# Graph attention on eight cores: adjacency and context fetched in 512 KB transfers, and the order of the start and of VectorE's work changed

## What was changed

The host lays the adjacency out by block (128 partitions x 4 KB, contiguous) instead of by piece (8 KB for each partition), and the context by pairs of blocks. Each piece and each context chunk is fetched as two transfers of 512 KB, each with its own semaphore, and ScalarE's masks and VectorE's dot products wait for their own half only. The small weight vector is loaded from ScalarE's queue, so that W is first in SyncE's. In the first chunk TensorE does high and low parts block by block and takes up the second half of the groups for two blocks before the last block's first half; the second row words are prepared sooner. In the loop two of VectorE's four `low` operations go behind the next chunk's dot products and clip. In the last chunk the halves of masks and words are interleaved. The left dot products write to a buffer of their own.

```diff
+        ljunk = sb("left_dot_products", [P, 4, CIN])
-                sp.dma_start(cring[:, c % NCB, :, :], ctx_in[c]).then_inc(s_ctx[c % NCB], 16)
+                for h in range(2):
+                    sp.dma_start(cring[:, c % NCB, h * HALF:(h + 1) * HALF, :], ctx_in[c, h]).then_inc(s_ctx[c % NCB][h],
+                                                                                                    16)
...
-                if a == NP - 1:
-                    for s in range(PB):
-                        sp.dma_start(ring[:, a % NAB, s, :], adj[a][:, s, :]).then_inc(s_adjl[s], 16)
-                    return
-                sp.dma_start(ring[:, a % NAB, :, :], adj[a]).then_inc(s_adj[a % NAB], 16)
+                for s in range(PB):
+                    sp.dma_start(ring[:, a % NAB, s, :], adj[a, s]).then_inc(s_adj[a % NAB][s], 16)
...
-            sp.dma_start(wsmall[:, :], w_small[:, :]).then_inc(s_wc, 16)
             sp.dma_start(W[:, :, :], w_common.rearrange("(p h) k -> p h k", p=P)).then_inc(s_w, 16)
...
-            for pair in range(CB // 2):
-                for jb in (2 * pair, 2 * pair + 1):
-                    x_high_ready(jb)
-                    pe.wait_ge(s_half, jb + 1)
-                    high_half(jb, range(GB))
-                    if jb == CB - 2:
-                        repeat_rows(1)
-                for jb in (2 * pair, 2 * pair + 1):
-                    low_half(jb, range(GB))
+            for jb in range(HALF):
+                x_high_ready(jb)
+                pe.wait_ge(s_half, jb + 1)
+                high_half(jb, range(GB))
+                low_half(jb, range(GB))
+            repeat_rows(1)
+            x_high_ready(HALF)
+            pe.wait_ge(s_half, HALF + 1)
+            high_half(HALF, range(GB))
             pe.wait_ge(s_arow, 4)
-            for jb in range(CB):
+            for jb in range(HALF):
                 pe.wait_ge(s_word, jb + 1)
                 block(jb, range(GB, G)).then_inc(s_mm, 1)
+            x_high_ready(CB - 1)
+            pe.wait_ge(s_half, CB)
+            high_half(CB - 1, range(GB))
+            for jb in range(HALF, CB):
+                pe.wait_ge(s_word, jb + 1)
+                high_half(jb, range(GB, G))
+                low_half(jb, range(G)).then_inc(s_mm, 1)
...
+            act.dma_start(wsmall[:, :], w_small[:, :]).then_inc(s_wc, 16)
...
             def keep(a):
-                act.wait_ge(s_adj[a % NAB], 16 * (a // NAB + 1))
                 for jb in (PB * a, PB * a + 1):
+                    act.wait_ge(s_adj[a % NAB][jb % PB], 16 * (a // NAB + 1))
                     nc.scalar.activation(piece(jb), piece(jb), ACT.Relu, scale=KEEP).then_inc(s_keep, 1)
...
             for c in range(1, NCH - 1):
                 pack(c)
                 words(c * CB)
                 low(c, (0, 1))
                 words(c * CB + 1)
-                low(c, (2, 3))
                 words(c * CB + 2)
                 words(c * CB + 3)
-                if c + 1 < NCH:
-                    right_dots(c + 1)
-                    clip(c + 1)
+                right_dots(c + 1)
+                clip(c + 1)
+                low(c, (2, 3))
+                within(c + 1)
...
-        cols = in_core_order(rows.T, k).reshape(NCH, P, CB // PB, PB, M).transpose(0, 2, 1, 3, 4)
+        cols = in_core_order(rows.T, k).reshape(NCH, P, CB // PB, PB, M).transpose(0, 2, 3, 1, 4)
...
-            "adj": np.ascontiguousarray(cols).reshape(NP, P, PB, M),
-            "ctx": in_core_order(ctx, k).reshape(NCH, P, CB, CIN),
+            "adj": np.ascontiguousarray(cols).reshape(NP, PB, P, M),
+            "ctx": np.ascontiguousarray(in_core_order(ctx, k).reshape(NCH, P, 2, CB // 2, CIN).transpose(0, 2, 1, 3, 4)),
```

More of the change, by code:

```diff
@@ L40, in build @@
     NCH, _, _, D = x.shape
-    CIN = ctx_in.shape[3]
+    CIN = ctx_in.shape[4]
     HID = w_common.shape[0]
     HB = HID // P
+    HALF = CB // 2
     NP = adj.shape[0]
@@ L140, in build @@
         s_wc = sem("weight_vectors_and_biases_in")
-        s_ctx = [sem(f"context_in{k}") for k in range(NCB)]
+        s_ctx = [[sem(f"context_in{k}_half{h}") for h in range(2)] for k in range(NCB)]
         s_x = [sem(f"x_in{k}") for k in range(NXB)]
         s_xown = [sem(f"own_x_in{k}") for k in range(OWN)]
-        s_adj = [sem(f"adjacency_in{k}") for k in range(NAB)]
+        s_adj = [[sem(f"adjacency_in{k}_block{s}") for s in range(PB)] for k in range(NAB)]
         s_const = sem("constants_ready")
@@ L170, in build @@
         s_wordl = sem("last_words_of_first_groups_ready")
-        s_adjl = [sem(f"last_adjacency_in{k}") for k in range(PB)]
         s_half = sem("first_words_of_first_groups_ready")
@@ L280, in _ @@
                         sp.wait_ge(g_p1, a - 1)
-                    sp.dma_start(slot[a % 2], adj[a].rearrange("p s i -> p (s i)")).then_inc(g_adj[a % 2], 16)
+                    for s in range(PB):
+                        sp.dma_start(slot[a % 2][:, s * M:(s + 1) * M], adj[a, s]).then_inc(g_adj[a % 2], 16)
                 for c in range(NCH):
@@ L484, in keep @@
             def keep(a):
-                act.wait_ge(s_adj[a % NAB], 16 * (a // NAB + 1))
                 for jb in (PB * a, PB * a + 1):
+                    act.wait_ge(s_adj[a % NAB][jb % PB], 16 * (a // NAB + 1))
                     nc.scalar.activation(piece(jb), piece(jb), ACT.Relu, scale=KEEP).then_inc(s_keep, 1)
             def keep_block(jb):
-                act.wait_ge(s_adj[jb // PB], 16)
+                act.wait_ge(s_adj[jb // PB][jb % PB], 16)
                 nc.scalar.activation(piece(jb), piece(jb), ACT.Relu, scale=KEEP).then_inc(s_keep0, 1)
@@ L494, in keep_last @@
                 a, s = divmod(jb, PB)
[L495 to L498, removed]
+                if h == 0:
+                    act.wait_ge(s_adj[a % NAB][s], 16 * (a // NAB + 1))
                 w = piece(jb)[:, h * BANK:(h + 1) * BANK]
@@ L564, in _ @@
             keep_block(0)
-            keep_block(1)
             exponentials(0)
             row_words_low(0)
-            high(0)
+            high(0, (0,))
+            keep_block(1)
+            high(0, (1, 2, 3))
+            row_exponentials(1)
             keep_block(2)
+            row_words_high(1)
+            row_words_low(1)
             keep_block(3)
-            row_exponentials(1)
-            row_words_low(1)
-            row_words_high(1)
             squares(1)
@@ L584, in _ @@
                     keep(PPC * c + 1)
+            high(NCH - 1, (0, 1))
             keep_last(JB - 4, 0)
-            high(NCH - 1, (0,))
+            high(NCH - 1, (2,))
             keep_last(JB - 3, 0)
-            high(NCH - 1, (1, 2))
+            high(NCH - 1, (3,))
+            keep_last(JB - 4, 1)
             keep_last(JB - 2, 0)
-            high(NCH - 1, (3,))
+            keep_last(JB - 3, 1)
             keep_last(JB - 1, 0)
-            for jb in range(JB - CB, JB):
-                keep_last(jb, 1)
+            keep_last(JB - 2, 1)
+            keep_last(JB - 1, 1)
             finish(0)
@@ L623, in _, with dot, left_dots @@
             nc.vector.tensor_copy(ident16[:, :], ident[:, :]).then_inc(s_id, 1)
[L624 to L629, removed]
+            def dot(junk, source, v, target, done):
+                nc.vector.scalar_tensor_tensor(out=junk, in0=source, scalar=1.0, in1=v, op0=ALU.mult,
                                                op1=ALU.mult, accum_out=target).then_inc(done, 1)
-            def left_dots(c):
-                dve.wait_ge(s_ctx[c], 16)
-                for s in range(CB):
+            def left_dots(c, blocks=range(CB)):
+                for s in blocks:
+                    dve.wait_ge(s_ctx[c][s // HALF], 16)
                     g = c * CB + s
-                    dot(cring[:, c, s, :], ps[:, 6, 0:CIN], l8[:, g:g + 1], s_ldot)
+                    if g >= 4:
+                        dve.wait_ge(s_ldot, g - 3)
+                    dot(ljunk[:, g % 4, :], cring[:, c, s, :], ps[:, 6, 0:CIN], l8[:, g:g + 1], s_ldot)
             def right_dots(c, blocks=range(CB)):
-                dve.wait_ge(s_ctx[c % NCB], 16 * (c // NCB + 1))
                 for s in blocks:
+                    dve.wait_ge(s_ctx[c % NCB][s // HALF], 16 * (c // NCB + 1))
                     jb = c * CB + s
@@ L643, in right_dots @@
                         dve.wait_ge(s_dot, jb - CB + 1)
-                    dot(cring[:, c % NCB, s, :], vr[:, :], r[:, jb:jb + 1], s_dot)
+                    dot(djunk[:, jb % 4, :], cring[:, c % NCB, s, :], vr[:, :], r[:, jb:jb + 1], s_dot)
             def clip(c):
@@ L649, in clip, with within @@
                 nc.vector.tensor_scalar(rc[:, cols], r[:, cols], -REACH, REACH, ALU.max, ALU.min).then_inc(s_rc, 1)
+            def within(c):
                 dve.wait_ge(s_sq, 2 * (c + 1))
@@ L734, in _ @@
             dve.wait_ge(s_v, 1)
-            left_dots(0)
+            left_dots(0, range(HALF))
+            left_dots(0, range(HALF, CB))
             left_terms(0)
```

(34 more changed lines are left out.)

## The program it belongs to

```python
# x (8192, 256), adj (8192, 8192) of 0 and 1, context (8192, 512), W_common (256, 512)
in_fts = context @ W_common.T
left = in_fts @ w_left + b_left
right = in_fts @ w_right + b_right
logits = left[:, None] + right[None, :]
logits = jnp.where(logits >= 0, logits, 0.2 * logits)
logits = jnp.where(adj <= 0.0, -jnp.inf, logits)
coefs = jax.nn.softmax(logits, axis=-1)
x = layernorm(x + relu(coefs @ x))
```

## Where the time went without the edit

| | before |
|---|---|
| time, median of 3 runs | 207.72 us (206.77 to 208.49) |
| the profiled execution's own time | 206.51 us |
| its span on the slowest core (core 5) | 204.7 us |
| TensorE matmul busy | 180.2 us (88%) |
| VectorE busy | 175.0 us (85%) |
| ScalarE busy | 124.6 us (61%) |
| DMA | 60.63 MB, mean 296 GB/s |
| TensorE clock granted, mean of the core | 0.990 |

### Profiler output for the unedited kernel

How to read it: one execution, slowest core, us unless ns; L and a number is a source line. 1 busy time by engine, 2 the same in 40 slices (tenths; PEclk the granted TensorE clock), 3 DMA queues, 4 the chain that set the end, 5 groups by cost and what they waited for, 6 DMA issues and landing times.

```text
span 204.7 us, 4303 instructions; the slowest of 8 cores (202.6 to 204.7 us)
## 1 busy us (share of the span) xinstructions
PE 180.2 (88%) x1578; PEld 154.1 (75%) x1578; DVE 175.0 (85%) x464; ACT 124.6 (61%) x251; POOL 7.3 (4%) x22
## 2 busy tenths in 40 slices
PE   0667489999999999999999999998999899999920
PEld 0324378888888888888888888886888687888810
DVE  2089999989898989898989798987989697999870
ACT  2047487293948575766575675839493766567480
POOL 2000000000000000000000000000000000000470
PEclk9999999999999999999999999999999999999996
DMA  5999999999999999999999999999999999950033
GB/s 87 289 335 308 363 319 335 354 338 344 335 346 315 352 330 354 320 315 319 318 359 343 343 331 343 335 339 331 353 327 344 323 352 295 327 207 2 3 112 104
DMA packets 10393, 60.63 MB, mean 296 GB/s; under 512 B 1280, under 2 KB 1536, under 8 KB 4352
## 3 DMA queue, kind: packets, MB, share of 16 engines
q1 hardware_dynamic: 10368, 60.30, 88.6%
HBM read 59.25 MB, written 1.05 MB: 295 GB/s over the span
## 4 chain that ended last, share of the span: by engine, by line
DVE 37%; DMA 34%; PE 10%; ACT 7%; issue 7%; SPq 2%; POOLq 0%; POOL 0%; DVEq 0%
DMA adjacency_words<-in_adj 30%; DVE adjacency_words L691 14%; DVE dot_products L629 12%; ACT adjacency_words L487 5%; DMA context_ring<-in_ctx 4%; DVE x_pairs L683 4%; PE accumulators L364 4%; PE accumulators L365 3%; PE accumulators L368 3%; DVE adjacency_words L730 2%; SPq L238 1%; DVE row_statistics L813 1%; DVE right_clipped L649 1%; ACT x_pairs L514 1%; ACT rows_out L533 1%
## 5 line engine op out<-in xcount | busy, mean ns | idle before, releaser
L364 PE MATMUL accumulators<-x_pairs,adjacency_words 128*128 128x257 f16 x512 | 117.2, 273 | 6.0 <-DVE adjacency_words L730 2.4
L365 PE MATMUL accumulators<-x_pairs,adjacency_words 128*128 128x257 f16 x512 | 117.2, 273 | 0.0
L691 DVE SCALAR_TENSOR_TENSOR adjacency_words<-row_words,column_words,adjacency_words 128x1024 f32<-128x1024 f32 x56 | 70.5, 1279 | 8.4 <-ACT adjacency_words L487 8.4
L368 PE MATMUL accumulators<-x_pairs,adjacency_words 128*128 128x257 f16 x512 | 70.2, 273 | 0.0
L364 PEld LDWEIGHTS accumulators<-x_pairs,adjacency_words 128*128 128x128 f16 x512 | 50.1, 98 | 14.4 <-issue 4.6
L487 ACT ACTIVATE adjacency_words<-adjacency_words 128x1024 f32<-128x1024 f32 x56 | 55.9, 1045 | 3.4 <-DMA adjacency_words<-in_adj 3.3
L368 PEld LDWEIGHTS accumulators<-x_pairs,adjacency_words 128*128 128x128 f16 x512 | 50.1, 98 | 6.2
L365 PEld LDWEIGHTS accumulators<-x_pairs,adjacency_words 128*128 128x128 f16 x512 | 50.1, 98 | 6.1
L629 DVE SCALAR_TENSOR_TENSOR dot_products<-context_ring,v_right 128x512 f32<-128x512 f32 x64 | 40.5, 684 | 0.0
L524 ACT ACTIVATE squares<-x_ring 128x512 f32<-128x512 f32 x28 | 17.4, 622 | 20.4 <-DMA x_ring<-in_x 20.3
L683 DVE SCALAR_TENSOR_TENSOR x_pairs<-x_ring,x_factors_scaled,x_pairs 128x256 f16<-128x256 f32 x56 | 24.7, 481 | 0.0
(11 more groups left out here) (66 smaller groups left out, 86.8 us busy)
## 6 DMA issues: line engine op xcount, KB each, us to landing
adjacency_words<-in_adj SPq DMA_DIRECT2D x31, 1024.0 KB, 30.7
context_ring<-in_ctx SPq DMA_DIRECT2D x16, 1024.0 KB, 30.2
x_ring<-in_x SPq DMA_DIRECT2D x14, 512.0 KB, 29.5
own_x<-in_x SPq DMA_DIRECT2D x2, 512.0 KB, 13.9
adjacency_words<-in_adj SPq DMA_DIRECT2D x2, 512.0 KB, 29.2
out_rows<-rows_out SPq DMA_DIRECT2D x3, 256.0 KB, 3.2
w_common_rows<-in_w_common SPq DMA_DIRECT2D x1, 512.0 KB, 5.5
out_rows<-rows_out SPq DMA_DIRECT2D x2, 128.0 KB, 3.8
```

The source lines that it names most:

```text
L364: nc.tensor.matmul(ps[:, g, 0:D + 1], hi, X[:, 0, 0:D + 1], start=first, stop=False)
L365: nc.tensor.matmul(ps[:, g, 0:D + 1], lo, X[:, 0, 0:D + 1], start=False, stop=False)
L368: return nc.tensor.matmul(ps[:, g, 0:D + 1], hi, X[:, 1, 0:D + 1], start=False, stop=last)
L691: nc.vector.scalar_tensor_tensor(out=w, in0=arow[:, :], scalar=t[:, jb:jb + 1], in1=w, op0=ALU.max, op1=ALU.min).then_inc(s_word, 1)
```

## Forecast, written ahead of the run

The prediction took the transfers to set the pace from the middle on. It summed 207.7 us less 1.5 to 2 for finer arrival, with unknown change of transfer rate, to 205.8 us, range 202.0 to 209.3.

## Timing with the edit

The kernel now needs 1.3% more time.

| | before | after |
|---|---|---|
| time, median of 4 runs each | 207.8 us (206.77 to 208.49) | 210.49 us (209.07 to 211.65) |
| ratio, 95% interval | | 1.0127 (1.0078 to 1.0175) |
| the profiled execution's own time | 206.51 us | 210.49 us |
| its span on the slowest core | 204.7 us (core 5) | 208.7 us (core 2) |
| TensorE / VectorE / ScalarE busy | 180.2 / 175.0 / 124.6 us | 183.7 / 176.6 / 125.1 us |

The kernel became 1.27% slower.

A forecast was written before the change was run, and what follows sets the result against it.

The forecast's parts named there:

- What bounds the kernel: From the middle on: transfers set the pace, DMA share 1.00; TensorE gives back any lead from an earlier start.
- the transfer rate: DMA throughout: change left unknown, nothing taken off or added; one per cent worth 1.7 us by the landing at 171.56.
- finer arrival: Late adjacency piece landing at 171.56 us: half a piece is 1.5 us, so its first block is masked about 1.5 us sooner.
- its rival: Transfers: twice as many, runs half as long, rate down 3%, landing 5 us later, 211 us; slower by over 1%: 0.17.
- The start: Kernel start: 2 to 4 us less, mostly from TensorE's 3.31 us idle between 20 and 30; most becomes later waiting.
- The low parts behind the next clip: VectorE's reordered work in the loop: changes little, as TensorE's blocks follow each other without a wait; no size given.

## Review

### Why the prediction was wrong

It forecast 205.8 us, 1% faster, in a range of 202.0 to 209.3. The kernel takes 210.49 us against 207.8, a ratio of 1.0127.

**The main cause is the length of the runs**, the contiguous stretches of memory that a transfer reads for one partition. Cutting the 8 KB runs into 4 KB adds 6,016 packets per core. The DMA engines, busy without a gap between 20 and 180 us before and after, spend 186.1 instead of 182.7 us on the same 60 MB (mean of the cores), and between 30 and 180 us a core moves 327 to 330 GB/s where it moved 334 to 336. So pieces land later and TensorE waits for them. With the new transfers alone the kernel took 209.8 us against 207.6 (1.24% slower); with all of the reordering and the transfers of before it took 207.7 against 207.6; with 4 KB runs in transfers of 1 MB, as many as before, it took 211.61 against 207.31 (2.1% slower).

**What bounds the kernel: right.** The prediction held that the transfers set the pace from the middle on, and that an earlier start of TensorE would be given back. The measurements bear both out: the reordering without the new transfers changes nothing (207.7 us against 207.6), and a slower DMA reaches the end of the kernel.

**The step that failed: the transfer rate.** The prediction took 1.5 to 2 us off for data that arrives in finer steps and left the change of the transfer rate at zero, with the note that one per cent is worth 1.7 us. By that note the measured 1.9% (186.1 against 182.7) is 3.2 us the wrong way, and taking off 1.5 would have left 209.5 us, within half a per cent of the 210.49 measured. Both terms came out larger, 4.3 us lost to short runs and some 2 us won by finer arrival, so that their errors partly cancel. The trace of before held a hint of the price: it has packets of 4 KB (x, W, the last piece) beside those of 8 KB, at medians of 159 and 309 ns, so two short ones take 9 ns more than a long one. It was no more than a hint, as by the means of the same trace, 189.5 and 394.7 ns, two short ones would have looked cheaper. The prediction named as its rival that twice as many transfers with runs half as long lower the rate by 3% and lead to 211 us. That is what happened, with two thirds of the loss of rate, and the shorter runs suffice for it: with 4 KB runs and as many transfers as before the kernel took 211.61 us.

The Trainium skill, "DMA: Bandwidth & Descriptors", section "Why small descriptors are slow (HBM only)", names a fixed overhead of about three cycles per packet as one reason. The trace shows a price per packet too, 9 ns by the medians, that still counts at 4 KB when the DMA is the bound; whether those cycles are what it consists of, no run here shows.

**Finer arrival: right, and about the size too.** A wait for half a piece instead of a whole one was to bring 1.5 us. With the same 4 KB runs the kernel is 4.3 us slower than before when a whole megabyte is waited for and 2.2 us slower when each half is, a difference of 2.1 us. By the ratios (1.0210 and 1.0124) it is 1.8 us. The two were measured on different chips, each against the kernel before on its own, with an interval of 0.7 to 0.8 us either way. The gain is clear of that and doesn't pay for the shorter runs.

**The start: overestimated.** It was to be 2 to 4 us shorter, most of it out of TensorE's 3.31 us of idle time between 20 and 30 us; in the same stretch TensorE now idles for 2.97 us. On the slowest core the first dot products come at 9.94 instead of 10.65 us and the first matmul of a block at 18.29 instead of 18.99. Then the second piece's masks wait behind the row exponentials and start at 22.71 instead of 21.62 us, TensorE has gaps of 2.43 and 0.54 us, and its granted clock between 20 and 30 us averages 0.77 over the eight cores, before 0.90: part of the stretch runs at 1.2 GHz. The matmul time that is left after 30 us is 165.0 us on average over the cores, before 163.6: the lead of 0.7 us has become a lag of 1.4. It isn't what made the kernel slower, as the reordering on the transfers of before cost nothing.

**The low parts behind the next clip: a new wait that isn't the cause.** The change puts two of the four operations that make the low parts of x behind the next chunk's dot products, and the prediction said that this changes little. TensorE does wait for low parts now, 3.1 us in five waits on the slowest core. With those two operations put back the waits are gone and the kernel still took 210.73 us against 207.6, and with all of the reordering on the old transfers it took 207.7. As far as these measurements show, a piece that lands late makes TensorE wait once, whichever operand comes last.

What stays open: whether the number of transfers costs anything. The changed kernel has 752 more packets under 512 B; at 9 ns each, the median of such packets, an estimate from the trace is 0.4 us of DMA time, less than these measurements separate (with 4 KB runs all packets took 186.0 us of 16 engines with these packets and 185.9 without). Open too is whether the new order of the data in memory has a small share in the loss. Reading 4 KB at a time out of the old order was slow as well (325 to 335 GB/s between 100 and 150 us, before 339 to 343), but there the gaps between the runs cost time of their own. And that the price is a fixed 9 ns for each packet rests on medians; the means of the two kernels would give 4.

### What to carry to other kernels

Where the DMA is busy without a gap, the number of packets is a term of the sum: count the runs before and after from sizes and layout, and look for the price of one in packets of both sizes in the trace at hand, by medians as well as means, as the two can point apart. Asking for data in smaller pieces is worth the wait it shortens, but here it would have to be had without shorter runs per partition, and the one such way tried, half the partitions at a time, took 298.73 us. And an operand moved on or off the path of a late transfer changed here which engine the wait is put down to, not the time.

### What was not expected of the hardware

- Two packets of 4 KB took 318 ns at the median, one of 8 KB 309. With all 8 KB runs cut in two, at a DMA share of 1.00, the packets of a core took 186.1 instead of 182.7 us, 1.9% more.
- Loads of 64 partitions at a time, in the same 8 KB runs and on the same queue, moved 223 to 235 GB/s between 100 and 150 us where 128 partitions move 339 to 343; the kernel took 298.73 us against 207.31. An 8 KB packet took 573 ns at the median instead of 309. The Trainium skill, "DMA: Bandwidth & Descriptors", section "Rules for kernel authors", advises one transfer of 128 partitions, since two halves serialize on the same engines; the trace agrees with the advice: the price here is a third of the rate.
- 4 KB runs that lie 8 KB apart are slower than the same runs end to end: 219.94 us against 206.59 before, where the contiguous ones took 209.8 against 207.6. Between 30 and 60 us the cores moved 287 to 307 GB/s, with contiguous runs 319 to 328; why is open.
